# A product of messages and exponentials changes its engine in a stretch of running sums

## What was changed

GpSimd waits for the loads and does the products, in a loop over the 20 runs, as far ahead as loaded buffers let it. VectorE keeps only the scans. The counter `weighed` still orders a run's scans behind its product. Shapes, buffers, loads and stores stay.

```diff
@@ gpsimd, behind the gathers of node rows
+            gp.wait_ge(exp_done, 2)
+            with gp.Fori(0, RUNS // RING) as i:
+                for u in range(RING):
+                    gp.wait_ge(seg_in[u], BOTH * (i + 1))
+                    gp.tensor_tensor(seg[:, u, :, :], seg[:, u, :, :],
+                                     exp_w[:, bass.ds((RING * i + u) * RUN, RUN)].unsqueeze(2).to_broadcast([ROWS, RUN, MSGW]), ALU.mult).then_inc(weighed, 1)
             for u in range(RING):
                 gp.wait_ge(seg_out[u], BOTH * (RUNS // RING))
@@ vector
-            def weigh(i, u):
-                g = RING * i + u
-                v.wait_ge(seg_in[u], BOTH * (i + 1))
-                v.tensor_tensor(seg[:, u, :, :], seg[:, u, :, :],
-                                exp_w[:, bass.ds(g * RUN, RUN)].unsqueeze(2).to_broadcast([ROWS, RUN, MSGW]), ALU.mult).then_inc(weighed, 1)
-
             def run_sums(i, u, first=False):
                 g = RING * i + u
                 v.wait_ge(weighed, g + 1)
@@ vector
-            weigh(0, 0)
             for u in range(RING):
-                weigh((u + 1) // RING, (u + 1) % RING)
                 run_sums(0, u, first=(u == 0))
-            with v.Fori(1, RUNS // RING - 1) as i:
+            with v.Fori(1, RUNS // RING) as i:
                 for u in range(RING):
-                    weigh(i + (u + 1) // RING, (u + 1) % RING)
                     run_sums(i, u)
-            for u in range(RING):
-                if u < RING - 1:
-                    weigh(RUNS // RING - 1, u + 1)
-                run_sums(RUNS // RING - 1, u)
```

## The program it belongs to

```python
msg = leaky_relu(se @ W_msg, 0.01)            # 200000 x 64
att = sum(q * k, axis=-1)
e = exp(att - segment_max(att, dst)[dst])
denom = segment_sum(e, dst)
alpha = e / denom[dst]
agg = segment_sum(alpha[..., None] * msg, dst)
```

## Baseline

| what | value |
|---|---|
| median of 3 timed runs | 4923.23 us (4921.45 to 4960.19) |
| the profiled execution | 4937.84 us, of which the span is 4936.0 us |
| VectorE busy over the whole span | 2225.8 us (45%) |
| GpSimd busy over the whole span | 2367.8 us (48%) |
| stretch of running sums | about 3291 us (first load issued) to 3812 us (first gather) |

### Its profile

One profiled execution on the slowest core, in us unless ns is written; L12 is line 12 of the kernel. 1 busy time (PEld: TensorE's weight loads), 2 busy tenths in 40 slices (PEclk: granted clock), 3 DMA queues, 4 the chain that ended last, 5 costly groups with the idle time before them and its releaser, 6 DMA issues. The chain is left out here.

```text
span 4936.0 us, 75751 instructions
## 1 busy us (share of the span) xinstructions
PE 3590.1 (73%) x24417; PEld 2866.2 (58%) x24418; DVE 2225.8 (45%) x4426; ACT 1434.2 (29%) x2398; POOL 2367.8 (48%) x2029
## 2 busy tenths in 40 slices
PE   2299899899899888888887886830000039999998
PEld 2177667677666666666655664620000029999998
DVE  7345344444444444434343433359997062133204
ACT  0001233344455554555555554530000000000000
POOL 4788777777777666667666665610000700000000
PEclk9755555555555555555555555555555559999999
DMA  4144787987888877887877778766775218788885
GB/s 120 44 116 122 130 172 177 174 189 193 180 193 208 183 192 179 201 186 200 196 171 192 192 193 159 191 173 179 213 216 164 24 40 289 262 292 293 292 285 190
DMA packets 959184, 908.34 MB, mean 184 GB/s; under 512 B 745526, under 2 KB 832598, under 8 KB 953970
## 3 DMA queue, kind: packets, MB, share of 16 engines
q1 hardware_dynamic: 151339, 504.40, 33.0%
q10 hardware_dynamic: 672222, 288.90, 27.4%
q0 software_dynamic: 135472, 112.82, 10.9%
HBM read 558.46 MB, written 267.02 MB: 167 GB/s over the span
## 5 line engine op out<-in xcount | busy, mean ns | idle before, releaser
L446 POOL DMA_INDIRECT rows_mem<-node_projections,gidx x1600 | 2049.6, 1281 | 485.2 <-issue 479.5
L1247 PE MATMUL ps<-w_edge,feats 64*125 64x128 f32 x3200 | 1258.2, 495 | 76.2 <-DVE rows_mem L659 73.3
L1248 PE MATMUL ps<-wq,feats 128*125 128x64 f32 x3200 | 1088.2, 442 | 0.0
L1248 PEld LDWEIGHTS ps<-wq,feats 128*125 128x125 f32 x3200 | 788.8, 308 | 361.8 <-issue 361.7
L1247 PEld LDWEIGHTS ps<-w_edge,feats 64*125 64x125 f32 x3200 | 784.7, 304 | 339.2 <-issue 168.7
L656 DVE TENSOR_TENSOR rows_mem<-ps,rows_mem 125x256 f32<-125x256 f32 x400 | 169.9, 425 | 1669.4 <-PE ps L1248 1475.6
L1267 PE MATMUL ps<-count_mem 128*128 128x196 f16 x3136 | 606.1, 366 | 335.1 <-ACT ps L1038 311.6
L1033 ACT ACTIVATE count_mem<-ps,sixteen 128x392 f16<-128x392 f32 x784 | 452.1, 577 | 1299.9 <-PE ps L1267 958.1
L1267 PEld LDWEIGHTS ps<-count_mem 128*128 128x128 f16 x3136 | 457.4, 150 | 414.5 <-issue 376.5
L1065 ACT ACTIVATE count_mem<-count_mem,sixteen 128x896 fp8e4<-128x896 f16 x343 | 354.3, 1034 | 457.4 <-issue 456.7
L1324 PE MATMUL ps<-mem_a,ring 128*128 128x128 f16 (+1 forms) x7203 | 411.2, 220 | 67.0 <-DVE mem_a L872 67.0
(11 more groups left out here) (223 smaller groups left out, 2241.2 us busy)
## 6 DMA issues: line engine op xcount, KB each, us to landing
ring<-capped_counts SPq DMA_DIRECT2D x245, 784.0 KB, 4.5
feats<-in_edge_q SPq DMA_DIRECT2D x200, 500.0 KB, 5.4
counts_to_turn<-count_mem ACTq DMA_DIRECT2D x49, 1568.0 KB, 14.7
feats<-in_edge_k SPq DMA_DIRECT2D x200, 250.0 KB
messages<-msg_mem SPq DMA_DIRECT2D x200, 227.5 KB
seg<-messages SPq DMA_DIRECT2D x20, 2275.0 KB
running_sums<-seg ACTq DMA_DIRECT2D x20, 2275.0 KB
capped_counts_turned<-count_mem ACTq DMA_DIRECT2D x49, 784.0 KB
```

The source lines that it names most:

```text
L446: gp.indirect_dma_start(gat[:, u, j, :], None, table, bass.IndirectOffsetOnAxis(ap=gidx[:, u, j:j + 1], axis=0), bounds_check=last_node, o ...
L1247: pe.matmul(o[:, 0:2 * DIM], kf[h * DIM:(h + 1) * DIM, u, c * ROWS:(c + 1) * ROWS], w_edge[h * DIM:(h + 1) * DIM, :], start=True, stop=True)
L1248: m = pe.matmul(o[:, 2 * DIM:3 * DIM], qf[:, u, t * ROWS:(t + 1) * ROWS], wq[:, :], start=True, stop=True)
```

## Timing with the edit

Run time went up by 0.84%.

The changed kernel took 4978.60 us (median of 4 runs, 4965.60 to 4986.32); the kernel before took 4925.49 us (median of 4). The ratio is 1.0084 with a 95% interval of 1.0044 to 1.0123: slower, clear of the noise, by 41 us if one goes by the ratio and by 53 us if one goes by the two medians. That is about 1%, and the runs do not say on which side of 1% it lies.

What follows compares the result with a forecast made beforehand. VectorE was taken to bound the running sums; 18.0 us of scans plus 11.1 us of product make 29.1 us a run, 20 runs 582 us in place of 500, about +80 us: 5000 us, 8 in 10 between 4835 and 5050 us.

Steps and rivals of the forecast that it cites:

- scans and products shut each other out: Running sums: VectorE's scans and GpSimd's products, both reading SBUF, stay in series; a run costs 18.0 + 11.1 = 29.1 us.
- The price of GpSimd's product: Running sums: bounded at one to three times VectorE's 5.57 us, taken as two, 11.1 us a run.
- all waits for loads would vanish: Running sums: VectorE's waits for loads, 28.3 us over 20 runs, 1.4 us each on average, vanish behind scans and products.
- The way to the other side: Running sums: engines run side by side, about 20 us a run, 4835 us in all; faster by over 1% had chance 0.28.

## Looking back

### Why the prediction was right in direction and too high in size

**The main cause.** The changed kernel is slower because GpSimd's product and VectorE's scans, which read two operands from SBUF, do not run at the same time, so the products stayed in series with the scans and only became longer: 8.9 us on GpSimd against 5.6 us on VectorE. From the first product to the last scan the stretch took 529.1 us in place of 483.0. A series of 65 scans took 26.36 us in place of 18.02, with its first scan held for 8.7 us. With one of the scans' two operands moved to PSUM, and otherwise as changed, no scan was held, and the kernel took 4841.08 us (ratio to the kernel before 0.9846) in place of 4978.60 us (1.0084). The same move in the kernel before gained nothing (4929.74 us, 1.0025). With the scans left as they are and GpSimd's product replaced by a fill of the same buffer with ones, which reads nothing, no scan was held either (4810.41 us, 0.9779).

**That scans and products shut each other out: right.** The prediction expected it although no row of the kernel before showed it, and named the reads of SBUF by both engines as the reason, which the runs with the marks in PSUM and with the fills bear out. The Trainium skill's page "SBUF — State Buffer", under "Who interferes with whom", states that a VectorE instruction with two SBUF inputs contends with a GpSimd instruction that reads SBUF and not with one that only writes it. The runs agree in both halves: products of 8.9 us held scans for 8.7 us, while fills of 4.43 us held none.

**The price of GpSimd's product: too high.** The prediction bounded it at one to three times VectorE's 5.57 us and took twice, 11.1 us. Undisturbed it took 8.9 us (20 of 20 products, with the marks in PSUM), 1.6 times. This step made the sum 20 x 2.2 = 44 us too large. The mean of 11.6 us recorded for a product in the changed kernel is not its price, as it includes its own waiting for a series to end.

**That all waits for loads would vanish: only in part.** The prediction struck 28.3 us of waits. But 11.2 us of them is the wait for the very first load, ahead of any product, and that stayed. Only 17.1 us could go. This step made the sum 11 us too small, against the error of the product's price.

**The sum with the measured terms.** Longer products cost 20 x (8.9 - 5.57) = +67 us, and 17 us of waits for loads are gone, as a load now lands while scans or a product still hold VectorE. That leaves +50 us. A product and a series overlap a little where one follows the other: a steady run takes 26.57 us (3630.70 - 3604.13) in place of 18.02 + 8.9 = 26.92 us, 0.35 us less in each of 15 runs, where the kernel before gains 0.1 us in each of 20. That is -3 us, together +46 to +47 us, and 46.1 us was measured from the start of the first product to the end of the last scan. The forecast was +80 us for the stretch (82 unrounded): 82 less 44 for the product, plus 11 for the first wait, less 3 for the overlaps gives the same 46 us. It said 5000 us in all, and the time, 4978.60 us, lies in its range of 4835 to 5050 us. The greatest chance, 0.58, had been put on slower by over 1%, and the least, 0.14, on within 1%. The ratio of 1.0084 falls in the second, though its interval reaches to 1.0123 and the medians differ by 1.1%, so the direction is shown, and on which side of 1% the slowdown lies is not.

**The way to the other side.** The prediction said that, were the engines to run side by side, a run would take about 20 us, the stretch would shrink by some 90 us and the kernel would take 4835 us. With the operand in PSUM a run took 19 us, the stretch shrank by 100.2 us and the kernel took 4841.08 us, 81 us less than the kernel before. The way of reckoning was sound for kernels in which the engines do run side by side; that the total came within 6 us is in part luck, as the stretch gained 10 us more than was said, while 19 us of its gain do not show in the medians.

### What to carry to other kernels

Moving work to an idle engine at which it takes longer pays only if the two engines can run at once. Before elementwise work goes from VectorE to GpSimd, look at what VectorE does meanwhile: here scans with two SBUF operands made GpSimd's product (which reads SBUF) a link in the chain at 1.6 times its old price, and the same move with one scan operand in PSUM made the kernel 1.5% faster than before. In a profile the sign of such an exclusion is one instruction among many equal ones that lasts as long as the other engine's, while little of it shows as idle time or waits (VectorE idled 41.5 us in the stretch, 20.5 of them ahead of the first series): look at min and max, not at the mean. On the other engine the time spent held out is part of the instruction's recorded duration, here 20.29 us for a product of 8.9 us.

### What the runs showed of the hardware that was not expected

**A series of short instructions can keep the other engine out for its whole length.** Each scan is an instruction of its own, 277 ns behind the last (219 ns in the first series), but recorded with about 355 ns, so they overlap. A product that was ready at 3317.22 us got in at none of the some fifty places between two scans, but waited 11.5 us for the series to end. Two more, ready at 3397.66 and 3436.82 us, were recorded with 20.18 and 16.45 us and likewise ended 8.74 us behind the end of their series. The scans of the first series start from a constant, those of the others from a value in SBUF; as the first series kept a product out too, the two streams that a scan reads are enough for it. In the other direction GpSimd got in during the 0.2 us between two series, where the next one waits for its counter, and held VectorE for 8.7 us. The Trainium skill's page "SBUF — State Buffer", under "SBUF: two separate sides", says that whichever starts first gets the shared ports for the whole instruction and the other blocks. The long scans agree; the product shows that "the whole instruction" became the whole series for VectorE.

**TensorE's granted clock changed and the time didn't.** The profiled run of the changed kernel with the scans' marks in PSUM had a mean granted clock of 0.997, against 0.604 in the kernel before. Of its five runs the two at 0.997 took 4811.57 and 4854.80 us, and the three at 0.605 or 0.606 took 4840.19 to 4844.59 us. Of the 13 runs of the kernel before beside it, the two at 0.997 took 4917.86 and 4922.92 us, and the others, at 0.603 or 0.604, took 4907.76 to 4940.57 us. Between 1000 and 2000 us, in the long first stretch, the clock was at its upper level (1.00, 2.4 GHz) in the profiled run with the marks in PSUM and at its lower (0.50, 1.2 GHz) in that of the kernel before. The same group of float32 matmuls of the first stretch, with the marks in PSUM and then in the kernel before:

```profile
L1242 PE MATMUL ps<-w_edge,feats 64*125 64x128 f32 x3200 | 1258.4, 495 | 67.9 <-DVE rows_mem L665 65.0
```

```profile
L1247 PE MATMUL ps<-w_edge,feats 64*125 64x128 f32 x3200 | 1258.2, 495 | 76.2 <-DVE rows_mem L659 73.3
```

One matmul is recorded with 495 ns at either level. The ends of matmuls are modelled in this profile, so the durations alone would prove little, but the times of whole runs say the same. So the gain from moving the marks to PSUM (4841.08 us) does not come from the clock.
